# The second MLP layer of a graph network in plain fp32 with a contraction of 64, two units in turn, in place of a two-part split

## The edit

The second layer is computed from `hidden` and the fp32 weights as they are. Each tile takes one fp32 matmul of 64 partitions, on those of its unit, and the tiles of units a and b follow one another, into two banks; four steps for pairs of groups replace eight for groups. The split on VectorE, the two partial activations on ScalarE and the rounded weights are gone. The load of the edge attributes waits for the one before it.

```diff
-                    act.wait_ge(s_split, (k - 1) * 2 + (half + 1))
-                nc.scalar.activation(hidden[:, a:b], hidden_ps[:, 0:b - a], ACT.Silu, scale=1 / math.sqrt(HID))
-                for u in (0, 1):
-                    r = slice(u * HID, (u + 1) * HID)
-                    last = nc.scalar.activation(hidden_parts[r, u * UNIT + a:u * UNIT + b], hidden_ps[r, 0:b - a],
-                                                ACT.Silu, scale=1 / math.sqrt(HID))
-                last.then_inc(s_hid, 1)
+                nc.scalar.activation(hidden[:, a:b], hidden_ps[:, 0:b - a], ACT.Silu, scale=1 / math.sqrt(HID))\
+                  .then_inc(s_hid, 1)
...
-            def split(k, half):
...
-            def mlp(it, g):
-                ab, ts = GROUPS[g]
-                pe.wait_ge(s_split, it * 2 + (1 + g // 4))
-                pe.wait_ge(s_prod, it * NG + (g + 5))
-                for k, t in enumerate(ts):
-                    for part in (w2_high, w2_low):
-                        last = nc.tensor.matmul(w_ps[g % 4][:, k * W_COLS:(k + 1) * W_COLS],
-                                                hidden_parts[:, ab * UNIT + t * P:ab * UNIT + (t + 1) * P],
-                                                part[:, :], start=part is w2_high, stop=part is w2_low)
-                last.then_inc(s_w, 1)
+            def mlp_pair(it, q):
+                pe.wait_ge(s_hid, it * 2 + (1 + q // 2))
+                pe.wait_ge(s_prod, it * NG + (2 * q + 6))
+                for k, t in enumerate(STEPS[q]):
+                    for ab in (0, 1):
+                        r = slice(ab * HID, (ab + 1) * HID)
+                        last = nc.tensor.matmul(w_ps[(2 * q + ab) % 4][:, k * W_COLS:(k + 1) * W_COLS],
+                                                hidden[r, t * P:(t + 1) * P],
+                                                w_of((r.start, r.stop), C_W2, W_COLS), start=True, stop=True)
+                        if k == len(STEPS[q]) - 1:
+                            last.then_inc(s_w, 1)
...
             with pe.Fori(0, n_it) as it:
-                mlp(it, 3)
+                mlp_pair(it, 1)
                 turn(it, 0)
-                mlp(it, 4)
                 sum_group(it, 0)
-                mlp(it, 5)
                 hidden_half(it + 1, 0)
+                mlp_pair(it, 2)
                 turn(it, 1)
-                mlp(it, 6)
                 sum_group(it, 1)
                 sum_group(it, 2)
                 sum_group(it, 3)
-                mlp(it, 7)
+                mlp_pair(it, 3)
                 hidden_half(it + 1, 1)
                 sum_group(it, 4)
-                mlp(it + 1, 0)
                 sum_group(it, 5)
+                mlp_pair(it + 1, 0)
                 sum_group(it, 6)
-                mlp(it + 1, 1)
-                mlp(it + 1, 2)
                 sum_group(it, 7)
```

More of the change, by code:

```diff
@@ L34 @@
 F32 = mybir.dt.float32
-F32R = mybir.dt.float32r
 I32 = mybir.dt.int32
@@ L149, in build @@
     hidden = sb("hidden", [P, UNIT])
-    hidden_parts = sb("hidden_parts", [P, 2 * UNIT], F32R)
-    w2_high = sb("w2_high", [P, W_COLS], F32R)
-    w2_low = sb("w2_low", [P, W_COLS], F32R)
     small = sb("small", [P, 2 * O_S + 2 * FEAT + 2 * 6])
@@ L205, in build @@
     s_hid_mm = sem("hidden_multiplied")
-    s_hid = sem("hidden_high_part_ready")
-    s_split = sem("hidden_low_part_ready")
-    s_w2 = sem("w2_split")
+    s_hid = sem("hidden_ready")
     s_w = sem("mlp_weights_ready")
@@ L303, in _ @@
                     c = bass.ds((v + 1) * PAIR_ATTR, PAIR_ATTR)
+                    sp.wait_ge(s_attr, v * 16 + 16)
                     sp.dma_start(attr[:, c], attr_d[:, c]).then_inc(s_attr, 16)
@@ L473, in _ @@
             nc.vector.tensor_scalar(diag[:, n_units:], eye, passes[:, 0:1], None, ALU.mult).then_inc(s_diag, 1)
[L475 to L478, removed]
             dve.wait_ge(s_rows, 1)
@@ L621, in add_sums @@
                 add(sums_v, 2 * V_CH, 2 * V_CH, V_CH, 4, 1, 2, P + k0 + WINDOW, 2 * P).then_inc(s_added, 1)
-            split(0, 0)
             dve.wait_ge(s_zeroed, 2)
@@ L643, in _ @@
                         point(it, v, 0)
-                        split(it, 1)
                         select(it, v, 0)
@@ L654, in _ @@
                         add_sums(it, 1, at_node(1))
-                        split(it + 1, 0)
                         move_window(v, 1, j)
@@ L743, in hidden_half @@
                 pe.wait_ge(s_edges[half], k * 16 + 16)
+                if first:
+                    pe.wait_ge(s_weights[1], 16)
                 if half or not first:
@@ L794, in _ @@
             hidden_half(0, 1, True)
-            pe.wait_ge(s_w2, 1)
-            for g in range(3):
-                mlp(0, g)
+            mlp_pair(0, 0)
             pe.wait_ge(s_ctl, 1)
```

## The computation

```python
h_s = s @ lin1_ws * a * _inv(S_IN)
h_v = jnp.einsum('nci,cd->ndi', v, lin1_wv) * a[:, :, None] * _inv(V_IN)
hid = jax.nn.silu(edge_scalars @ fc_w1 * _inv(R))          # edges x 64
w = hid @ fc_w2 * _inv(FC_HID)                             # edges x 224
w1, w2, w3, w4, w5 = jnp.split(w, [64, 128, 160, 192], axis=-1)
es = h_s[edge_src]
ev = h_v[edge_src]
e0 = edge_attr[:, :1]
e1 = edge_attr[:, 1:4]
m_s1 = w1 * es * e0
m_s2 = w4 * jnp.einsum('eci,ei->ec', ev, e1) * _inv(3)
m_v1 = (w2 * es)[:, :, None] * e1[:, None, :]
m_v2 = w3[:, :, None] * ev * e0[:, :, None]
m_v3 = w5[:, :, None] * jnp.cross(ev, e1[:, None, :]) * _inv(2)
agg_s = jax.ops.segment_sum(mid_s, edge_dst, num_segments=n) * inv_nn
agg_v = jax.ops.segment_sum(mid_v, edge_dst, num_segments=n) * inv_nn
...
x = _layernorm(x + out)
```

## The kernel as it stood

| what | before |
|---|---|
| median of three runs | 1194.36 us |
| span of the profiled execution | 1185.6 us |
| mean granted TensorE clock | 0.981 |
| busy share of PE, DVE, POOL, ACT | 85%, 83%, 73%, 22% |
| the chain that ended last, by engine | POOL 38%, issue 38%, DMA 7%, DVE 5%, PE 5% |
| VectorE on the split of the hidden layer (L563) | 145.3 us |

### Its profile

One profiled execution on the slowest core, in us unless ns is written; L12 is line 12 of the kernel. 1 busy time (PEld: TensorE's weight loads), 2 busy tenths in 40 slices (PEclk: granted clock), 3 DMA queues, 4 the chain that ended last, 5 costly groups with the idle time before them and its releaser, 6 DMA issues.

```text
span 1185.6 us, 22667 instructions
## 1 busy us (share of the span) xinstructions
PE 1007.3 (85%) x4436; PEld 641.5 (54%) x4436; DVE 986.3 (83%) x2705; ACT 266.7 (22%) x532; POOL 862.0 (73%) x843
## 2 busy tenths in 40 slices
PE   6788988889888898888988889888898888988694
PEld 6455555555555555555555555555555555555394
DVE  5888888888889888888888888888888888887475
ACT  3221222222222222222222222222221222212122
POOL 6677777777777777777777777777777777777214
PEclk8999999999999999999999999999999999999797
DMA  6433333333333333333333333333333333333602
GB/s 180 114 81 95 80 94 96 79 96 81 94 94 80 94 81 93 94 80 94 81 93 94 80 94 81 93 95 80 96 80 95 95 79 96 79 96 93 148 14 68
DMA packets 109309, 107.67 MB, mean 91 GB/s; under 512 B 57334, under 2 KB 87584, under 8 KB 109140
## 3 DMA queue, kind: packets, MB, share of 16 engines
q0 software_dynamic: 38976, 66.57, 21.6%
q1 hardware_dynamic: 66932, 38.93, 12.2%
q10 hardware_dynamic: 3392, 2.06, 0.6%
HBM read 103.44 MB, written 4.05 MB: 91 GB/s over the span
## 4 chain that ended last, share of the span: by engine, by line
POOL 38%; issue 38%; DMA 7%; DVE 5%; PE 5%; POOLq 3%; DVEq 1%; ACT 1%; SPq 0%; ACTq 0%
POOL arena L364 38%; DMA arena<-h_table,index 6%; PE bank L843 3%; POOLq L234 2%; DVE arena L552 2%; DVE selector L593 1%; DMA dst_units<-dst_units_dram 1%; PE bank L772 1%; DVE arena L543 1%; DVE sums_v L608 1%; POOL arena L254 1%; POOLq L359 1%; PE bank L757 0%; POOLq L349 0%; DVEq L636 0%
## 5 line engine op out<-in xcount | busy, mean ns | idle before, releaser
L364 POOL DMA_INDIRECT arena<-h_table,index x812 | 824.8, 1016 | 260.1 <-issue 241.3
L772 PE MATMUL bank<-arena,selector 128*128 128x416 f32 x1624 | 623.9, 518 | 29.4 <-DVE arena L552 29.4
L772 PEld LDWEIGHTS bank<-arena,selector 128*128 128x128 f32 x1624 | 287.0, 191 | 231.8 <-issue 167.1
L757 PE MATMUL bank<-w_high,hidden_parts 128*128 128x224 f32 x818 | 298.1, 389 | 117.8 <-DVE arena L552 117.2
L552 DVE TENSOR_TENSOR arena<-bank,arena 128x288 f32<-128x288 f32 x812 | 334.2, 447 | 0.0
L757 PEld LDWEIGHTS bank<-w_high,hidden_parts 128*128 128x128 f32 x818 | 156.5, 191 | 206.4 <-DVE arena L552 177.6
L543 DVE TENSOR_TENSOR arena<-bank,arena 128x256 f32<-128x256 f32 x464 | 180.8, 390 | 87.6 <-DMA arena<-h_table,index 71.9
L757 PE MATMUL bank<-w_low,hidden_parts 128*128 128x224 f32 x818 | 204.9, 276 | 0.0
L398 ACT ACTIVATE hidden<-bank 128x512 f32<-128x512 f32 x118 | 64.2, 544 | 605.2 <-PE bank L746 605.2
L757 PEld LDWEIGHTS bank<-w_low,hidden_parts 128*128 128x128 f32 x818 | 157.2, 192 | 39.1 <-issue 38.2
L563 DVE TENSOR_TENSOR hidden_parts<-hidden,hidden_parts 64x512 fp32r<-64x512 f32 x234 | 145.3, 621 | 6.8 <-ACT hidden_parts L402 1.6
(11 more groups left out here) (63 smaller groups left out, 296.9 us busy)
## 6 DMA issues: line engine op xcount, KB each, us to landing
edges<-edges_dram SPq DMA_DIRECT2D x59, 256.0 KB, 3.0
arena<-h_table,index POOLq DMA_INDIRECT x812, 2.5
edges<-edges_dram SPq DMA_DIRECT2D x59, 192.0 KB
index<-src_dram SPq DMA_DIRECT2D x174, 2.0 KB, 1.6
attr<-attr_dram SPq DMA_DIRECT2D x59, 28.0 KB
arena<-x_dram SPq DMA_DIRECT2D x1, 1120.0 KB, 6.2
index<-src_dram SPq DMA_DIRECT2D x58, 1.0 KB
h_table<-arena ACTq DMA_DIRECT2D x1, 880.0 KB, 5.5
```

The source lines that it names most:

```text
L364: pool.indirect_dma_start(out=gathered[:, j, :], out_offset=None, in_=table, in_offset=bass.IndirectOffsetOnAxis(ap=index[g // 2][:, col:c ...
L757: last = nc.tensor.matmul(w_ps[g % 4][:, k * W_COLS:(k + 1) * W_COLS], hidden_parts[:, ab * UNIT + t * P:ab * UNIT + (t + 1) * P], part[:, ...
L772: last = nc.tensor.matmul(sums_ps[ab][:, 0:PROD], selector[:, j * P:(j + 1) * P], products[:, g, k, :], start=(t == 0), stop=(t == TILES - 1))
```

## On the chip

New time over old: 0.9497, so faster.

The kernel after took 1135.09 us (median of 4 runs, 1132.75 to 1135.37), the kernel before 1194.34 us on the same chip: a ratio of 0.9497, with a 95% interval of 0.9485 to 0.951. That is 5% faster and outside the range of the prediction.

What follows compares the result with a forecast made beforehand. The prediction took GpSimd's gathers as the bound: 824.8 us busy plus 241.3 us issue, 1066 us or 18.4 us for each of 58 iterations. Expecting nothing back in the loop, it forecast 1193 us, range 1184 to 1218 us.

Steps and rivals of the forecast that it cites:

- GpSimd as the bound of the loop: In the loop, GpSimd issues gathers without a pause, 18.4 us an iteration, waiting 4.9 us in all for VectorE's products.
- Neither lies on the path that sets the end, so I expect nothing back in the loop: In the loop, removing 2.5 us an iteration of VectorE work and some ScalarE time was to gain nothing.
- Long gathers set aside: In the loop, gathers apart from recurring long ones were said to stay at 0.95 us whatever VectorE does.
- Overlap of the two row halves on TensorE: Second layer on TensorE: 28 records in about 2.6 us if halves overlap, TensorE 14.8 us an iteration, under 18.4.
- The strongest way to the other side: On TensorE, halves not overlapping: 17.5 of 18.4 us, losing 0.6 us an iteration, 1229 us; chance of slower 0.23.
- The shorter end of the loop: At the end of the loop, the shorter sequence may give about 1 us once.

## Review

### Why the prediction was wrong

**The main cause.** GpSimd's gathers set the pace of the loop, and VectorE was lengthening them. A gather waits, about 0.13 us after its start, for the end of a VectorE operation that reads two SBUF tensors and was running before the gather began. The split of the hidden layer, the subtractions by which VectorE made its low part, was made of such operations. It also pushed the selector, the 1.23 us operation that makes the matrix by which TensorE sums over destinations, onto the next gather. So three gathers in a row took 1.10, 1.51 and 1.02 us in the median in place of 0.95 at the head of nearly every iteration, and one took 1.1 us near its end. Summed over the 812 gathers the excess over 0.947 us was 55.8 us before and 4.5 us after; those 51.3 us are nearly all of the 54.6 us by which the profiled span fell. With the split alone taken out of the kernel before, TensorE's old work left in, it took 1143.1 us; with equal operations put back into the kernel after, TensorE's new work left in, 1190.1 us. On the same occasion the kernel before took 1192.95 us.

**GpSimd as the bound of the loop:** right. Its gathers follow one another in both kernels with gaps of 0.30 us, 0.32 at the most, and the time put down to VectorE's products is 4.9 and 11.0 us in all.

**"Neither lies on the path that sets the end, so I expect nothing back in the loop":** this step, on VectorE's 2.5 us of split an iteration, failed. VectorE was seen only as the maker of products that free a slot, and as such it had time to spare. That its operations can lengthen the gathers themselves was not considered; they did by 51.3 us in all, 0.88 us an iteration.

**Long gathers set aside:** the prediction took 18.4 us an iteration for GpSimd's own pace and said that "apart from their recurring long ones" the gathers "stand at 0.95 us whatever VectorE does". The recurring long ones were the whole matter. Fourteen gathers of 0.95 us with 0.30 us before each are 17.5 us, and the kernel after takes 17.6 us an iteration; the excess was in view as the mean of 1016 ns against the usual 0.95 us, and 812 times that difference of about 0.07 us is over 50 us. A mean above the common value is a question to ask of the trace: which instances are long, and what else runs then.

**Overlap of the two row halves on TensorE:** right, but undersized. The two halves start 6 to 8 ns apart, and a pair of records of 224 columns follows the last after 0.19 us, as the prediction had it. But the first and the last pair of each group take 0.28 to 0.29 us, so that the second layer takes 3.45 us of TensorE's time an iteration, from the start of each of its records to the next record on TensorE, where the sum had 2.6; the kernel before, where the sum had 3.1, takes 4.74 by the same measure. None of this decides the time: the kernel without the split but with TensorE's old work came within 9.4 us of the kernel after by their spans, and 8.4 of those are again longer gathers.

**The strongest way to the other side,** halves that do not overlap, did not come about.

**The shorter end of the loop:** estimated at 1 us; from the last gather to the end of the span the traces show 3.1 us less. The kernel before with the split alone taken out has 1.8 us less there with the old sequence, so how much is the shorter sequence's is not shown.

**How firm the gain is.** It rests partly on where the selector falls. In the kernel after it starts 0.09 us after a gather in the median, too late to hold it, and ends just before the moment of the next; when a mere register load put it 0.28 us later, the kernel took 1144.94 us (one run). With operations of the split's kind that read one input from PSUM, which do not themselves hold a gather up, the pushed selector alone made the fifth of an iteration's 14 gathers 1.71 us and the kernel 1174.77 us (one run).

### What to carry to other kernels

Where GpSimd's gathers set the pace, look at their single durations by place in the loop, and hold each long one against the VectorE operation that ends inside it; the operations that read two SBUF tensors and start before the gather are the ones to move, to shorten or to feed from PSUM. Idle time on an engine does not show that its work is free: removing off-path work paid 5% here, through the instructions of the engine that was on the path. When a change shifts the phase of such an operation by some tenths of a microsecond, the time can move by ten, so time each variant and do not reason from busy shares alone.

### What the runs showed of the hardware

That a gather, a DMA issued from GpSimd, is held up by a VectorE operation with two SBUF inputs had not been expected. In every trace the held gather ends about 0.82 us after the end of that operation (its usual 0.95 us less the 0.13 us ahead of the moment at which it waits). An operation of the same length with one input from PSUM does nothing to it: in the kernel whose added subtractions read so, 115 gathers met one of them and none was more than 0.01 us over. An operation with a single SBUF input and none from PSUM was never placed so that it could tell, so what the runs set against each other is two SBUF inputs and one of each kind.

The Trainium skill, SBUF — State Buffer, section Who interferes with whom, states that a VectorE instruction with two SBUF inputs contends with a GpSimd instruction that reads SBUF, and that one with at most one SBUF input outside the 2-port modes does not. The traces agree, with a gather held for 0.57 us by the selector and those 115 not held. The Trainium skill, SBUF — State Buffer, section Summary: rules for kernel authors, states that the second of the two to issue blocks until the first is done. The traces agree where VectorE's operation is first: those that started 0.129 us or more ahead of a gather made it wait for their end. Where the gather is first, or at most 0.027 us behind, they do not: VectorE's operation then takes 0.07 us more at the most (0.41 us in place of 0.35), though the gather lasts 0.95 us. So the gather is exposed only at one moment, about 0.13 us after its start. That this moment is the read of the gather's index column from SBUF is likely, but no run here shows it.
